# Attention in a fused transformer block: the last query block of a head pair turned by VectorE in squares and moved by transfers

## The chip, the core and the metric

The kernel runs on one core of a Trainium2 chip. The metric is device time in microseconds, the median of several executions. The engines are TensorE (PE: matmuls; PEld: loading of weights), VectorE (DVE), ScalarE (ACT), GpSimd (POOL) and SyncE (SP), which here only issues transfers. Each engine works through its own list in order, and semaphores join the lists. SBUF is the on-chip memory of 128 partitions, PSUM the memory that TensorE writes.

## The reference

One block of a transformer with adaptive layer norm: x is 4 x 1024 x 256; 16 heads of 64; then a top-2 mixture of 8 experts.

```python
h = _layernorm(x) * (1 + ca) + sa
kv = (h @ w_kv_down) @ w_kv_up ; k, v = kv[..., :HD], kv[..., HD:]
q = h @ w_q
att = einsum('bqhd,bkhd->bhqk', q, k) * HEAD_SIZE ** -0.5
att = softmax(where(causal, att, -inf))
y = einsum('bhqk,bkhd->bqhd', att, v) ; x = x + ga * (y @ w_out)
h = _layernorm(x) * (1 + cb) + sb
x = x + gb * ffn(h)          # 8 experts, the best 2 of each token, all in fp32
```

## The kernel before

There are four stages: an opening (layer norm, latent, values; until about 110 us), attention (to about 1183 us), the output projection with the routing of tokens, and the experts. The change touches attention.

Attention works on 32 pairs of heads (4 batches x 8 pairs). The body of pair n handles 16 units: unit u is query block u // 2 (128 queries) of head u % 2, against the u // 2 + 1 key blocks that the causal mask leaves. `both` writes out the bodies of the first two and last two pairs; the others are a hardware loop of two bodies. Within a body each engine has a fixed order:

- TensorE: for each u `score(u)` (L740), then `turn(u - 2)` (L751): the exponentials of unit u - 2 are turned, 128x128 block by block, by matmuls with the identity (L762), so that keys lie on partitions. After each odd u come the `values` (L766) of the query block two units back: for each key block and each of the two heads one matmul (L776) into bank p_y. So the turns of units 14 and 15 and the values of query blocks 6 and 7 of pair n stand in the first four units of the body of pair n + 1. `project` at u = 0, 2, 5, 7 computes the queries and keys of the next pair.
- VectorE: `maximum` (L862; it also copies the masked scores to SBUF), its half of the copies of turned blocks from PSUM (`take`, L883), `part_low` (L856), which makes the low part of the projected numbers, and `result` (L890), the copy of p_y.
- ScalarE: `exponent` (L818), its half of the copies (L836), `part_high`.
- SyncE: per pair it loads values (L653; it waits until the pair before is finished) and weights (L647, L648), issues 24 transfers within SBUF (L660) that lay out high and low parts of queries and keys of the next pair, and then sends the reciprocal row sums to memory and reads them back spread out (L679, L684).
- GpSimd: per pair, once the scales are there, it multiplies the result by them (L712) and stores it (L714).

Of the kernel before, what the change touches and what calls it, by code (L numbers as in the profile page):

```python
# [18 lines left out]
ALU = mybir.AluOpType  # L19
# [9 lines left out]
P = 128  # L29
# [94 lines left out]
def block_kernel(nc, x, wkd, wku, wq, wo, wg, gamma, beta, w1, b1, w2, b2, c, wmod, out):  # L124
    top = ExitStack()
    with top:
# [51 lines left out]
        with ExitStack() as mem:  # L178
# [11 lines left out]
            taken = {n: sem("a_" + n) for n in ("s_done", "max_done", "y_copied", "invT_copied", "pT_act", "pT_dve", "projected")}  # L190
# [366 lines left out]
ROUNDS = [(n + 3) // 4 for n in BLOCKS]  # L557
# [7 lines left out]
VALUES_LAG = 2  # L565
PROJECT_AT = (0, 2, 5, 7)
SCALES_AT = 11


def attend(nc, sb, sem, mem, shared, wq, wku, v_d, y_d, r_d, hT, latT, ident, causal, early_loads, early_tile):  # L570
# [17 lines left out]
    scales = cut.take(T)  # L588
    nmax = sb("a_nmax", [P, 2, UNITS], ctx=mem)
# [25 lines left out]
    QK = 12 * DMA  # L615
# [26 lines left out]

    def sync(sp):
# [6 lines left out]
        def load_values(n, k):  # L650
            p = n % PAIRS
            need(sp, pv_done, QT * (n - 1))
            sp.dma_start(vals[:, k, :, :], v_d[ds(column(n), T), ds(p * P, P)].rearrange("(j p) n -> p j n", p=P)).then_inc(v_ready[k], DMA)  # L653

        def lay_out(n, k, c):
# [5 lines left out]
            sp.wait_ge(low_done, 4 * n + 2 * c + 1)  # L661
            move(q_s[k][lo, 0, col], high[lo, 0, col])
            move(q_s[k][hi, 0, col], low[lo, 0, col])
            move(q_s[k][hi, 1, col], high[hi, 0, col])
            move(q_s[k][lo, 1, col], low[hi, 0, col])
            sp.wait_ge(low_done, 4 * n + 2 * c + 2)
            move(k_a[k][lo, 0, col], high[lo, 1, col])
            move(k_a[k][hi, 0, col], low[lo, 1, col])
            move(k_a[k][hi, 1, col], high[hi, 1, col])
            move(k_a[k][lo, 1, col], low[hi, 1, col])  # L670
# [16 lines left out]
        def body(n, k):  # L687
            if not is_last(n):
                load_values(n + 1, 1 - k)
            if not (isinstance(n, int) and n >= NP - 2):  # L690
                load_weights(n + 2, k)
            if not is_last(n):
                lay_out(n + 1, 1 - k, 0)
                lay_out(n + 1, 1 - k, 1)
# [10 lines left out]
        both(sp, body)  # L705
        spread_scales(NP - 1)

    def gpsimd(pool):
        def body(n, k):
            pool.wait_ge(y_copied, QT * (n + 1))  # L710
# [6 lines left out]
    def tensor(pe):  # L717
# [47 lines left out]

        def values(n, k, i):  # L766
# [6 lines left out]
            need(pe, y_copied, QT * n + i)  # L773
# [7 lines left out]
        def body(n, k):  # L781
            for u in range(UNITS):
# [3 lines left out]
                elif not is_first(n):  # L786
                    turn(n - 1, UNITS + u - LAG)
                if u % 2 == 1:
# [3 lines left out]
                    elif not is_first(n):  # L792
                        values(n - 1, 1 - k, QT + i)
# [9 lines left out]
        turn(NP - 1, UNITS - 2)  # L803
        values(NP - 1, 1, QT - 2)
        turn(NP - 1, UNITS - 1)
# [3 lines left out]
        values(NP - 1, 1, QT - 1)  # L809
# [826 lines left out]
```

## Time and profile before

| | |
|---|---|
| median of 3 runs | 1899.18 us (1895.98 to 1899.5) |
| the profiled execution | 1897.16 us |
| its span | 1895.1 us |
| TensorE busy in the span | 1805.0 us (95%) |
| VectorE, ScalarE, GpSimd busy | 58%, 44%, 22% |
| share of TensorE in the chain that ended last | 82% |
| layout transfers L660 | 768, 128 KB each |

In a timeline row stand the start, the duration, the engine, the line and the operation; a row of several instructions (x8) is merged. "Idle before" in brackets names what the engine waited for. SPq is SyncE's queue of transfers, and its duration is the issuing, not the moving. In the chain view each row is a piece of the chain that ended last, and its second number is what that piece added to the chain.

### The profile page before, as it was taken

The numbers are of one execution on the slowest core, as the hardware profiler recorded it, in microseconds if no ns is written. First come the engines' busy times: TensorE is split into PE (matmuls) and PEld (weight loads), VectorE is DVE, ScalarE is ACT, GpSimd is POOL, SyncE is SP. The second block draws the span as 40 slices with busy tenths as digits, with TensorE's granted clock in tenths as the row PEclk, the third lists the DMA queues.
The fourth block names the chain that finished last, engine by engine and source line by source line (L and its number), as shares of the span: only waits on it lengthen the run. The fifth ranks groups of instructions, "written<-read, shape, count | busy, mean of one in ns | idle before, by whom it ended". The sixth has DMA issues, their size and how long they took to land.

```text
span 1895.1 us, 46352 instructions
## 1 busy us (share of the span) xinstructions
PE 1805.0 (95%) x13484; PEld 1476.8 (78%) x13485; DVE 1096.2 (58%) x3469; ACT 832.6 (44%) x2023; POOL 419.1 (22%) x483
## 2 busy tenths in 40 slices
PE   6979999999999999999999999997399999999997
PEld 3437777777778777777778778886399999999997
DVE  4626666666667676666667675788433333333332
ACT  1326666666666666666666664222111111111111
POOL 1100101010010101010100101377533434343433
PEclk9989999999999999999999999999599999999999
DMA  4675575656656575756666565679677777788774
GB/s 154 250 210 130 135 174 131 165 135 162 150 145 160 137 170 126 171 141 157 144 152 160 137 161 148 207 232 322 236 190 195 199 196 200 200 195 201 190 195 115
DMA packets 240453, 330.56 MB, mean 174 GB/s; under 512 B 24256, under 2 KB 159276, under 8 KB 240272
## 3 DMA queue, kind: packets, MB, share of 16 engines
q1 hardware_dynamic: 213456, 279.54, 53.9%
q0 software_dynamic: 21312, 42.98, 11.6%
q10 hardware_dynamic: 5632, 7.40, 1.1%
q8 instruction: 25, 0.41, 0.1%
q14 instruction: 28, 0.23, 0.0%
HBM read 173.05 MB, written 57.03 MB: 121 GB/s over the span
## 4 chain that ended last, share of the span: by engine, by line
PE 82%; DVE 4%; DMA 2%; POOL 2%; issue 2%; SPq 1%; ACT 1%; DVEq 0%; POOLq 0%; ACTq 0%
PE p_s L747 16%; PE p_y L776 15%; PE p_t L762 13%; PE p_s L1516 13%; PE p_t L1527 13%; PE p_p L727 6%; PE p_p L730 3%; POOL expert_rows L1099 1%; PE p_t L1505 1%; PE p_s L1125 1%; DMA expert_rows<-again,c_posu 1%; DVE c_st L1240 1%; DMA again<-expert_rows 1%; DVE again L1325 1%; ACT again L1207 0%
## 5 line engine op out<-in xcount | busy, mean ns | idle before, releaser
L868 DVE CUSTOM_DVE_ANT_0 arena<-p_s,causal 128x640 f32<-128x640 f32 (+7 forms) x512 | 385.4, 753 | 302.9 <-issue 238.0
L747 PE MATMUL p_s<-qk 128*128 128x512 f32 (+2 forms) x1536 | 452.4, 404 | 1.0 <-DMA qk<-parts 1.0
L823 ACT ACTIVATE arena<-arena,a_nmax 128x640 f32<-128x640 f32 (+7 forms) x512 | 398.8, 779 | 62.4 <-DVE a_nmax L868 55.0
L747 PEld LDWEIGHTS p_s<-qk 128*128 128x128 f32 x1536 | 260.6, 190 | 111.4 <-issue 75.1
L762 PE MATMUL p_t<-ident,arena 128*128 128x128 f32 x2304 | 336.7, 273 | 0.1
L776 PE MATMUL p_y<-arena 128*64 128x128 f32 x4608 | 308.1, 278 | 2.3 <-DVE arena L890 2.3
L836 ACT COPY arena<-p_t 128x512 f32<-128x512 f32 (+3 forms) x448 | 191.4, 457 | 259.5 <-PE p_t L762 259.4
L762 PEld LDWEIGHTS p_t<-ident,arena 128*128 128x128 f32 x2304 | 272.4, 140 | 27.1 <-ACT arena L823 0.5
L712 POOL TENSOR_TENSOR arena<-arena 128x1024 f32<-128x1024 f32 x32 | 75.3, 2353 | 985.3 <-DMA arena<-row_scales 985.3
L776 PEld LDWEIGHTS p_y<-arena 128*64 128x64 f32 x4608 | 246.3, 136 | 45.1 <-issue 44.6
L1557 ACT ACTIVATE again<-p_s,channels 128x128 f32<-128x128 f32 x284 | 80.9, 368 | 456.0 <-PE p_s L1516 456.0
L1516 PEld LDWEIGHTS p_s<-again 128*128 128x128 f32 x2272 | 267.6, 194 | 6.2 <-DVE again L1571 1.4
L1516 PE MATMUL p_s<-again 128*128 128x128 f32 x2272 | 268.2, 277 | 2.0 <-issue 1.0
L1527 PE MATMUL p_t<-arena,again 128*128 x1136 | 257.4, 380 | 1.6 <-DVE again L1577 0.8
L1527 PEld LDWEIGHTS p_t<-arena,again 128*128 128x128 f32 x1136 | 210.6, 190 | 27.9 <-issue 2.5
L1486 POOL DMA_INDIRECT out_dram<-latT,e_name x71 | 113.7, 1601 | 307.7 <-DVE latT L1583 293.7
L883 DVE COPY arena<-p_t 128x512 f32<-128x512 f32 (+1 forms) x320 | 178.5, 591 | 4.4 <-PE p_t L762 0.6
L1571 DVE TENSOR_SCALAR again<-p_t,channels 128x128 f32<-128x128 f32 x142 | 51.8, 407 | 219.7 <-PE p_t L1505 219.7
L727 PE MATMUL p_p<-hT,a_wq 128*128 (+1 forms) x256 | 128.8, 627 | 7.9 <-DMA a_wk<-in_L_attn_w_kv_up_dram 6.5
L1125 PE MATMUL p_s<-again 128*128 128x256 f32 x512 | 115.3, 382 | 0.0
L1125 PEld LDWEIGHTS p_s<-again 128*128 128x128 f32 x512 | 95.7, 190 | 12.3 <-issue 0.3
L816 ACT CAST parts<-p_p 128x512 fp32r<-128x512 f32 x128 | 74.7, 584 | 68.7 <-PE p_p L727 64.4
(157 smaller groups left out, 1484.4 us busy)
## 6 DMA issues: line engine op xcount, KB each, us to landing
qk<-parts SPq DMA_DIRECT2D x768, 128.0 KB, 2.9
again<-in_L_ffn_W_dram SPq DMA_DIRECT2D x71, 1024.0 KB, 8.2
values<-b_v SPq DMA_DIRECT2D x32, 512.0 KB, 2.9
arena<-values SPq DMA_DIRECT2D x32, 512.0 KB, 4.2
arena<-row_scales SPq DMA_DIRECT2D x64, 256.0 KB, 4.1
attended<-arena POOLq DMA_DIRECT2D x32, 512.0 KB, 2.9
again<-attended SPq DMA_DIRECT2D x16, 1024.0 KB, 5.9
again<-expert_rows SPq DMA_DIRECT2D x71, 129.5 KB, 3.2
```

The lines of the kernel that those rows point to most:

```text
L727: mm = pe.matmul(p_p[:, :], w_q[:, k, kc, :], hT[:, kc, ds(at, 512)], start=(kc == 0), stop=(kc == KC - 1))
L747: mm = pe.matmul(p_s[h][:, at:at + w], q_s[k][:, h, i * P:(i + 1) * P], keys[:, h, at:at + w], start=(part == 0), stop=(part == 1))
L762: mm = pe.transpose(p_t[:, (at % 2) * 512 + (j % 4) * P:(at % 2) * 512 + (j % 4 + 1) * P], prob[:, u % 4, j * P:(j + 1) * P], ident[:, :])
L776: mm = pe.matmul(p_y[h * D:(h + 1) * D, 0:P], vals[:, k, j, h * D:(h + 1) * D], probT[:, i % 2, h, j, :], start=(j == 0), stop=(j == i), s ...
L823: act.activation(prob[:, u % 4, 0:w], scor[:, u % 2, 0:w], ACT.Exp, scale=-1.0, bias=nmax[:, k, u:u + 1], accum_out=rsum[:, k, u:u + 1]).t ...
L836: act.copy(probT[:, i % 2, h, 4 * r:4 * r + blocks, :].rearrange("p j c -> p (j c)"), p_t[:, (at % 2) * 512:(at % 2) * 512 + blocks * P]). ...
L868: dve.tensor_tensor_reduce(out=scor[:, h, 0:w], in0=p_s[h][:, 0:w], in1=causal[:, T - w:T], scale=-SCALE, scalar=3e38, op0=ALU.add, op1=AL ...
L883: dve.tensor_copy(probT[:, i % 2, h, 4 * r:4 * r + blocks, :].rearrange("p j c -> p (j c)"), p_t[:, (at % 2) * 512:(at % 2) * 512 + blocks ...
L1125: mm = pe.matmul(p_o[g % 2][:, j * C:(j + 1) * C], y_t[:, j // 2, a, (j % 2) * P:(j % 2 + 1) * P], w_o[:, a, :], start=(a == 0), stop=(a = ...
L1486: pool.indirect_dma_start(outf[:, :], bass.IndirectOffsetOnAxis(ap=name[:, j % 4, 0:1].bitcast(U32), axis=0), yo[:, j % 2, :], None, bound ...
L1516: mm = pe.matmul(p_h[k][:, f * P:(f + 1) * P], w1_t[:, k, c, f * P:(f + 1) * P], xT[:, c, :], start=(c == 0), stop=(c == KC - 1))
L1527: mm = pe.matmul(p_o[:, 0:C], hT[:, k, f, :], w_all[:, ds(e, 1), f * C:(f + 1) * C].rearrange("p a n -> p (a n)"), start=(f == 0), stop=(f ...
```

## The change

The last query block of a pair (units 14 and 15, 8 key blocks each) is no longer turned by TensorE. `turn_squares` on VectorE transposes the exponentials of one unit in 32x32 squares with one instruction, from `prob` into the new tile `pieces`. A square transpose leaves each square within its 32 partitions. So 16 transfers (`move_squares`) carry the squares of both heads from partition group a to group b, into the tile `spread`: 8 are issued by SyncE (a = 0, 1) and 8 by GpSimd (a = 2, 3), each with 32 partitions x 2 runs of 1 KB (64 KB). Then `last_values` does the 16 matmuls per pair of key blocks and heads from `spread`; on TensorE it stands after the turn in unit 6 of the next body, and `last_result` on VectorE ahead of the maximum of unit 7. GpSimd's eight transfers stand in its list behind a one-column operation that waits for the squares.

For SyncE the eight moves come first in a body, then the layouts, then values and weights, then the row scales. The layouts of queries and of one of the two key copies are joined, and so 16 transfers replace 24, with the same bytes. Buffers of the later routing plan move into a region that is free by then.

```diff
-ROUNDS = [(n + 3) // 4 for n in BLOCKS]
+BY_BLOCKS = UNITS - 2
+ROUNDS = [(n + 3) // 4 if u < BY_BLOCKS else 0 for u, n in enumerate(BLOCKS)]
+SQ = 32
+QUADS = P // SQ
+QL = QT - 1
+LAST_VALUES_AT = 6
...
+    def move_squares(eng, n, k, half_of):
+        if half_of == 0:
+            eng.wait_ge(squares_done, 2 * (n + 1))
+        else:
+            eng.wait_ge(squares_done, 2 * (n + 1))
+            eng.tensor_tensor(ready[:, :], ident[:, 0:1], ident[:, 0:1], ALU.mult)
+        for a in (2 * half_of, 2 * half_of + 1):
+            for b in range(QUADS):
+                eng.dma_start(spread[b * SQ:(b + 1) * SQ, :, a, :, :].rearrange("p h j q -> p h (j q)"),
+                              pieces[a * SQ:(a + 1) * SQ, :, b, :, :].rearrange("p h j q -> p h (j q)")
+                              ).then_inc(moved[k][half_of], DMA)
...
-            sp.wait_ge(low_done, 4 * n + 2 * c + 1)
-            move(q_s[k][lo, 0, col], high[lo, 0, col])
...
             sp.wait_ge(low_done, 4 * n + 2 * c + 2)
-            move(k_a[k][lo, 0, col], high[lo, 1, col])
...
+            move(qk[k][lo, 0:2, 0, col], parts[lo, 0, :, col])
+            move(qk[k][hi, 0:2, 0, col], parts[lo, 1, :, col])
+            move(qk[k][hi, 0:2, 1, col], parts[hi, 0, :, col])
+            move(qk[k][lo, 0:2, 1, col], parts[hi, 1, :, col])
...
         def body(n, k):
+            if not is_first(n):
+                move_squares(sp, n - 1, 1 - k, 0)
             if not is_last(n):
+                lay_out(n + 1, 1 - k, 0)
+                lay_out(n + 1, 1 - k, 1)
                 load_values(n + 1, 1 - k)
...
     def gpsimd(pool):
         def body(n, k):
-            pool.wait_ge(y_copied, QT * (n + 1))
+            move_squares(pool, n, k, 1)
+            pool.wait_ge(y_copied, QL * (n + 1))
+            pool.wait_ge(y_last, n + 1)
             pool.wait_ge(scales_in, 2 * DMA * (n + 1))
...
+        def last_values(n, k):
+            for m in range(2):
+                pe.wait_ge(moved[k][m], MOVES * (half(n, k) + 1))
+            pe.wait_ge(y_copied, QL * (n + 1) + (0 if is_last(n) else 1))
+            for j in range(QT):
+                for h in range(2):
+                    mm = pe.matmul(p_y[h * D:(h + 1) * D, 0:P].rearrange("p (a q) -> p a q", q=SQ),
+                                   vals[:, k, j, h * D:(h + 1) * D], spread[:, h, :, j, :],
+                                   start=(j == 0), stop=(j == QT - 1), skip_group_check=True)
+            mm.then_inc(last_done, 1)
...
+                if u == LAST_VALUES_AT and not is_first(n):
+                    last_values(n - 1, 1 - k)
...
+        def turn_squares(n, h):
+            dve.wait_ge(exp_done, UNITS * n + BY_BLOCKS + h + 1)
+            dve.transpose(pieces[:, h, :, :, :],
+                          prob[:, (BY_BLOCKS + h) % 4, :].rearrange("p (j b c) -> p b j c", b=QUADS, c=SQ)
+                          ).then_inc(squares_done, 1)
+        def last_result(n, k):
+            dve.wait_ge(last_done, n + 1)
+            dve.tensor_copy(yT[:, k, QL * P:], p_y[:, 0:P]).then_inc(y_last, 1)
...
+                if u == LAST_VALUES_AT + 1 and not is_first(n):
+                    last_result(n - 1, 1 - k)
                 maximum(n, k, u)
...
+                if u == 0 and not is_first(n):
+                    turn_squares(n - 1, 1)
+                if u == UNITS - 1:
+                    turn_squares(n, 0)
```

TensorE, kernel before, first units (0 to 3) of a body; p_s is a score, p_t a turn, p_y values, p_p a projection:

```order
L747 MATMUL p_s<-qk 128x256 x2
L762 MATMUL p_t<-ident,arena 128x128 x8
L727 MATMUL p_p<-hT,a_wq 128x512 x2
L747 MATMUL p_s<-qk 128x256 x2
L762 MATMUL p_t<-ident,arena 128x128 x8
L776 MATMUL p_y<-arena 64x128 x14
L747 MATMUL p_s<-qk 128x256 x2
L762 MATMUL p_t<-ident,arena 128x128
L730 MATMUL p_p<-latT,a_wk 128x512
L747 MATMUL p_s<-qk 128x256 x2
L762 MATMUL p_t<-ident,arena 128x128
L776 MATMUL p_y<-arena 64x128 x16
```

TensorE, changed kernel, the same units:

```order
L772 MATMUL p_s<-qk 128x256 x2
L752 MATMUL p_p<-hT,a_wq 128x512 x2
L772 MATMUL p_s<-qk 128x256 x2
L815 MATMUL p_y<-arena 64x128 x14
L772 MATMUL p_s<-qk 128x256 x2
L787 MATMUL p_t<-ident,arena 128x128
L755 MATMUL p_p<-latT,a_wk 128x512
L772 MATMUL p_s<-qk 128x256 x2
L787 MATMUL p_t<-ident,arena 128x128
```

The two rows of eight turns are gone, and so are the 16 rows of values behind unit 3. These stand now in unit 6, as the row that reads a_spread (TensorE, changed kernel, units 5 to 7):

```order
L815 MATMUL p_y<-arena 64x128 x2
L752 MATMUL p_p<-hT,a_wq 128x512 x2
L772 MATMUL p_s<-qk 128x512 x2
L787 MATMUL p_t<-ident,arena 128x128 x3
L798 MATMUL p_y<-a_spread,arena 64x128 x16
L772 MATMUL p_s<-qk 128x512 x2
L787 MATMUL p_t<-ident,arena 128x128 x3
L815 MATMUL p_y<-arena 64x128 x4
```

The wait for the moved squares is thus ahead of the score of unit 7.

GpSimd, kernel before, the pairs outside the loop, with the semaphores waited for:

```order
L712 TENSOR_TENSOR arena<-arena 128x1024 [waits a_scales_in,a_y_copied]
L714 DMA attended<-arena 128x1024 [waits a_scaled]
L712 TENSOR_TENSOR arena<-arena 128x1024 [waits a_scales_in,a_y_copied]
L714 DMA attended<-arena 128x1024 [waits a_scaled]
```

GpSimd, changed kernel, the same place:

```order
L662 TENSOR_TENSOR a_ready<-ident 128x1 [waits a_squares_done]
L665 DMA a_spread<-a_pieces 32x2x256 x8
L737 TENSOR_TENSOR arena<-arena 128x1024 [waits a_scales_in,a_y_last,a_y_copied]
L739 DMA attended<-arena 128x1024 [waits a_scaled]
L662 TENSOR_TENSOR a_ready<-ident 128x1 [waits a_squares_done]
L665 DMA a_spread<-a_pieces 32x2x256 x8
L737 TENSOR_TENSOR arena<-arena 128x1024 [waits a_scales_in,a_y_last,a_y_copied]
L739 DMA attended<-arena 128x1024 [waits a_scaled]
```

A pair's moves (L665) stand behind the multiplication and the store of the pair before it.

## Rows read from the trace of the kernel before

**Rows 1.** The page's chain that ended last, shares of the span by engine.

```profile
PE 82%; DVE 4%; DMA 2%; POOL 2%; issue 2%; SPq 1%; ACT 1%; DVEq 0%; POOLq 0%; ACTq 0%
```

**Rows 2.** Busy time by stretch: each engine, granted clock, DMA share, GB/s.

```profile
600.00:800.00 200.00, 200.00 (x1693) 156.68 (x1691) 134.47 (x442) 129.58 (x306) 17.61 (x12) 1.00 0.63 152
635.00:642.00 7.00, 7.00 (x64) 5.88 (x63) 5.68 (x17) 4.74 (x12) 0.00 (x0) 1.00 0.96 215
115.00:200.00 85.00, 79.46 (x562) 56.15 (x562) 47.84 (x127) 48.17 (x115) 3.18 (x2) 0.93 0.62 146
```

**Rows 3.** The chain over the first seven units of a body: start, length.

```profile
617.48 0.87 PE p_t L762 x8
618.35 1.72 PE p_p L727 x4
...
620.31 0.87 PE p_t L762 x8
621.18 1.68 PE p_y L776 x28
...
624.61 1.90 PE p_y L776 x32
...
630.59 0.33 PE p_t L762 x3
```

**Rows 4.** Timeline, TensorE: the first scores of two bodies that follow each other.

```profile
616.97 0.50 PE L747 MATMUL p_s<-qk 128*128 128x256 f32 x2
...
649.69 0.50 PE L747 MATMUL p_s<-qk 128*128 128x256 f32 x2
```

**Rows 5.** Timeline, VectorE and ScalarE at the boundary of two bodies.

```profile
614.86 1.22 DVE L868 CUSTOM_DVE_ANT_0 arena<-p_s,causal 128x1024 f32<-128x1024 f32 x1 [0.47 <-issue]
...
616.01 1.15 DVE L883 COPY arena<-p_t 128x512 f32<-128x512 f32 x2
616.21 1.15 ACT L823 ACTIVATE arena<-arena,a_nmax 128x1024 f32<-128x1024 f32 x1 [0.43 <-DVE a_nmax L868]
...
617.09 0.29 DVE L890 COPY arena<-p_y 128x128 f32<-128x128 f32 x1
...
617.52 0.28 DVE L868 CUSTOM_DVE_ANT_0 arena<-p_s,causal 128x128 f32<-128x128 f32 x1
```

**Rows 6.** Timeline, SyncE's queue and the VectorE copy that its row scales need.

```profile
628.53 15.55 SPq L660 DMA_DIRECT2D qk<-parts  x24
...
642.40 0.27 DVE L901 COPY a_rinvT<-p_p 16x128 f32<-16x128 f32 x1
...
644.28 0.43 SPq L679 DMA_DIRECT2D row_scales<-a_rinvT  x1
```

**Rows 7.** Timeline, GpSimd at the same boundary.

```profile
618.45 2.35 POOL L712 TENSOR_TENSOR arena<-arena 128x1024 f32<-128x1024 f32 x1 [29.08 <-DMA arena<-row_scales]
621.45 0.58 POOL L714 DMA_DIRECT2D attended<-arena  x1 [0.65 <-POOL arena L712]
```

**Rows 8.** Timeline, GpSimd in the routing stage: indirect transfers issued in a row.

```profile
1233.18 0.96 POOL L1099 DMA_INDIRECT expert_rows<-again,c_posu  x1 [0.30 <-issue]
1234.45 0.96 POOL L1099 DMA_INDIRECT expert_rows<-again,c_posu  x1 [0.30 <-issue]
```

**Rows 9.** The page's DMA issues: count, KB each, median us to landing.

```profile
qk<-parts SPq DMA_DIRECT2D x768, 128.0 KB, 2.9
...
arena<-values SPq DMA_DIRECT2D x32, 512.0 KB, 4.2
...
row_scales<-a_rinvT SPq DMA_DIRECT2D x32, 8.0 KB, 1.8
```

**Rows 10.** The chain at the end of attention.

```profile
1177.91 3.46 PE p_s L1125 x16
1181.37 1.90 PE p_y L776 x32
```

**Rows 11.** Timeline, GpSimd, the store of the last pair but one.

```profile
1174.68 0.58 POOL L714 DMA_DIRECT2D attended<-arena  x1 [0.30 <-POOL arena L712]
```

More of the change, by code:

```diff
@@ L588, in attend @@
     scales = cut.take(T)
+    pieces = sb("a_pieces", [P, 2, QUADS, QT, SQ], ctx=mem)
+    spread = sb("a_spread", [P, 2, QUADS, QT, SQ], ctx=mem)
+    ready = sb("a_ready", [P, 1], ctx=mem)
     nmax = sb("a_nmax", [P, 2, UNITS], ctx=mem)
@@ L614, in attend @@
     scaled = sem("a_scaled")
-    QK = 12 * DMA
+    squares_done = sem("a_squares_done")
+    moved = [[sem(f"a_moved{k}{m}") for m in range(2)] for k in range(2)]
+    last_done = sem("a_last_done")
+    y_last = taken["y_last"]
+    MOVES = QUADS * QUADS // 2 * DMA
+    QK = 8 * DMA
     NA, ND = ACT_BEFORE[NR], DVE_BEFORE[NR]
@@ L772, in values @@
             need(pe, pT_dve, ND * n + DVE_BEFORE[end])
-            need(pe, y_copied, QT * n + i)
+            need(pe, y_copied, QL * n + i)
+            if i == 1:
+                need(pe, y_last, n)
             for j in range(i + 1):
@@ L791, in body @@
                         values(n, k, i)
-                    elif not is_first(n):
-                        values(n - 1, 1 - k, QT + i)
+                    elif i == -2 and not is_first(n):
+                        values(n - 1, 1 - k, QL - 1)
+                if u == LAST_VALUES_AT and not is_first(n):
+                    last_values(n - 1, 1 - k)
                 if u in PROJECT_AT and not is_last(n):
@@ L802, in tensor @@
         early_tile(pe, 0)
-        turn(NP - 1, UNITS - 2)
-        values(NP - 1, 1, QT - 2)
-        turn(NP - 1, UNITS - 1)
+        values(NP - 1, 1, QL - 1)
         pe.wait_ge(invT_copied, NP - 1)
@@ L808, in tensor @@
         early_tile(pe, 1)
-        values(NP - 1, 1, QT - 1)
+        last_values(NP - 1, 1)
     def scalar(act):
@@ L820, in exponent @@
             act.wait_ge(max_done, UNITS * n + u + 1)
-            need(act, t_done, NR * n + FIRST_ROUND[u - 3] if u >= 4 else NR * (n - 1) + FIRST_ROUND[UNITS + u - 3])
+            if u >= 4:
+                act.wait_ge(t_done, NR * n + FIRST_ROUND[u - 3])
+            elif not is_first(n) and u < 2:
+                act.wait_ge(t_done, NR * (n - 1) + FIRST_ROUND[UNITS + u - 3])
+            elif not is_first(n):
+                act.wait_ge(squares_done, 2 * n + u - 3)
             act.activation(prob[:, u % 4, 0:w], scor[:, u % 2, 0:w], ACT.Exp, scale=-1.0,
@@ L842, in body @@
                     take(n, u - LAG)
-                elif not is_first(n):
-                    take(n - 1, UNITS + u - LAG)
                 exponent(n, k, u)
@@ L851, in scalar @@
         both(act, body)
-        take(NP - 1, UNITS - 2)
-        take(NP - 1, UNITS - 1)
     def vector(dve):
@@ L908, in body @@
                         result(n, k, i)
-                    elif not is_first(n):
+                    elif i < -1 and not is_first(n):
                         result(n - 1, 1 - k, QT + i)
+                if u == LAST_VALUES_AT + 1 and not is_first(n):
+                    last_result(n - 1, 1 - k)
                 maximum(n, k, u)
@@ L925, in vector @@
         both(dve, body)
+        turn_squares(NP - 1, 1)
         invert(NP - 1, 1)
         result(NP - 1, 1, QT - 3)
-        take(NP - 1, UNITS - 2)
         result(NP - 1, 1, QT - 2)
-        take(NP - 1, UNITS - 1)
         keep_scales(NP - 1)
-        result(NP - 1, 1, QT - 1)
+        last_result(NP - 1, 1)
     return sync, gpsimd, tensor, scalar, vector
@@ L1054, in early_loads @@
         for c in range(2):
-            sp.wait_ge(taken["qk_ready"][1][c], 12 * DMA * NP // 2)
+            sp.wait_ge(taken["qk_ready"][1][c], 8 * DMA * NP // 2)
         load(sp, 0)
```

39 lines of the change are left out of this document (11 added, 28 removed).

## The prediction, made before the changed kernel was run

> **What bounds the kernel now.** I read the page's chain first: 82% of the span is TensorE [rows 1]. Next the busy times by stretch: from 600 to 800 us TensorE is busy 200.00 of 200.00 us at a granted clock of 1.00, so in the attention stage a microsecond off TensorE's list is a microsecond off the kernel, unless a new wait takes its place [rows 2]. Last the chain and the timelines around one boundary between two head pairs, which is where the change works. The body of one pair starts with a score matmul at 616.97, the next at 649.69: a period of 32.72 us [rows 4]. All times below count from such a start (616.97 is 0). There are 32 pairs: 31 bodies finish the pair before them, and the last pair is finished behind the loop.
>
> **What leaves TensorE.** The 16 turns of units 14 and 15 stand in the chain with 0.87 us for each eight [rows 3]: 1.74 us a pair. The 32 value matmuls of the last query block (1.90 us) stay and move from the fourth unit of the next body to behind its seventh. Their moving operand is now four runs of 32 values with a stride; no row shows such a reading, so I take no change (bounds: nothing, or 1.90 us more at half rate; a gain is excluded, since the columns are the same). The seventh unit's turn begins in the old chain at 630.59 and takes 0.33, to 630.92, or +13.9; less the two eights and the moved 1.90 it ends at **+10.3**. That is when TensorE now asks for the moved squares. Copies off the lists of ScalarE and VectorE save nothing by themselves, as neither ends the chain.
>
> **When the squares are ready.** VectorE ends its last copies at 617.16. Then come the first square turn, the result copy (0.29), the maximum (0.28, about 0.36 with its read-out) and the second square turn [rows 5]. A square turn isn't in the trace. The nearest row by size is a 1024-wide pass, 1.22 us; the 512-wide copies at 0.57 each would give 1.15 for 1024, and two passes 2.4. I take 1.2: ready at 0.16 + 1.2 + 0.65 + 1.2 = **+3.2** (with 2.4: +5.6). ScalarE's last exponential ends at 617.36 [rows 5], before the second turn. VectorE's delay is hidden: ahead of score 2 TensorE has a projection of 1.72 and 28 value matmuls of 1.68 [rows 3], so it comes no earlier than +3.4, while maximum 0, which frees its bank, is done by +2.0; and two copies of 0.57 left the list.
>
> *A rule beside it.* The Trainium skill (Vector Engine (DVE) Microarchitecture Reference, 3.8) says the turning array passes one element a cycle and lane, as an ordinary pass does. By it the turn costs as the 1.22 us row does; half that rate would move the sum only through SyncE's half, as below.
>
> **SyncE's eight moves.** Its queue is free then: the row-scale transfers went out long before. It gives one layout transfer per 15.55 / 24 = 0.65 us [rows 6]. Eight moves: the last is issued at 3.2 + 7 x 0.65 = +7.8. Landing takes 1.8 us for 8 KB and 2.9 for a 128 KB layout [rows 9]; I take 2.5 for these 64 KB. SyncE's half lands at **+10.3**, just when it is asked for. With a turn of 2.4 us it would be +12.7.
>
> **GpSimd's eight moves decide.** They stand in its list behind the multiplication and the store of the pair before. The multiplication runs now from 618.45 for 2.35, the store is issued at 621.45 for 0.58 [rows 7]: GpSimd is free at **+5.1**, 1.9 us after the squares are ready. Does that move? It waits for the row scales, thus for SyncE. SyncE's 24 layouts ended at 644.08 and held the first row-scale transfer to 644.28, though VectorE had its operand ready at 642.67 [rows 6]. Now 16 transfers stand there. But the value and weight loads come just ahead of the row scales instead of at the head of the list, and a value load lands 4.2 us after its issue [rows 9], so the small transfer queues behind it. SyncE's arrival 1.6 us earlier is thus about used up; I take no shift. The bounds are 1.6 us earlier, and 1 to 2 us later if the DMA engines lag: they are at share 0.96 and 215 GB/s while layouts run [rows 2], against 202 GB/s issued, so eight layouts of 1.5 MB need about 7.3 us whatever their number.
> GpSimd then does a tiny operation (about 0.1, unshown; bounds 0 and 0.75) and goes to its first transfer, for which the gap behind an operation was 0.65 or, outside the loop, 0.30: first issue at +5.6. Eight direct transfers in a row aren't shown. Below, the store's own 0.58 plus the 0.06 that SyncE leaves would give 0.64 apart; above, the indirect sends stand 1.27 apart (0.96 and a gap of 0.30 [rows 8]). With the store's 0.58 and that gap it is 0.88. I take 0.76, nearest to the store row. Last issue 5.6 + 7 x 0.76 = +10.9, landed 2.5 later: **+13.4**.
>
> *A rule beside it.* The Trainium skill (DMA: Bandwidth & Descriptors, Rules for kernel authors) advises against handing transfers to several engines for bandwidth, as all use the same 16 DMA engines and only issue time is saved, and wants small transfers joined, since under 64 KB overhead is most of the cost. It speaks against this change: sixteen pieces of 64 KB. Its fit (Anatomy of one DMA) of 2.0 us plus bytes over 436 GB/s gives an estimate of 2.15 us of landing; with that for my 2.5 the total would be 11 us lower.
>
> **The sum.** TensorE waits 13.4 - 10.3 = 3.1 us in each body, against 1.74 saved: +1.36 us x 31 = +42 us. Nothing covers this wait, since TensorE's list is in order and full. Late stages of the period move with it, so it does not shrink by itself.
> The end of the loop: there the old chain has a tile of 3.46 at 1177.91 and the last values at 1181.37 [rows 10]. Without the turns these could start near 1179.5. VectorE has the squares about 3.2 us after its last copies (near 1173.3), but GpSimd stores pair 30 first (issue 1174.68, 0.58 [rows 11]); its moves go 1175.8 to 1181.1 and land at 1183.6: 2.2 us later than before. Then +2.
> The start: behind the second projection chunk the first score waited for eight layouts; it still does, so 0 (1 us more if the wider ones take longer). The experts' buffers that move into a freed region cost nothing, since the same operations run in the same order.
> Together +44 on a span of 1895.1; with the 2.1 us that lie around the profiled span (1897.16) it makes 1941, and since that run was 2.0 below the median of 1899.18, I say **1942**.
>
> **Rivals.**
> - *All squares land in time.* If GpSimd issues 0.45 us apart and starts at +5.2, and the landing is 1.8, they land at 5.2 + 3.2 + 1.8 = +10.2. Then only the savings remain: 31 x 1.74 = 54, and 1.9 at the end, thus 1895.1 - 56 + 4.1 = about 1843. For it: a short static transfer may cost less than the store, and SyncE's half is about on time. Against it: GpSimd is at its store until +5.1 in the rows. In between, a wait of 1.0 saves 0.74 x 31 = 23 and gives 1895.1 - 23 + 2 + 4.1 = 1878.
> - *Break-even.* A wait of 1.6 to 1.8, within the noise (a measurement here can tell about 0.2%, or 4 us, from no change).
> - *Dearer than forecast.* This is the slow side's tail, with one place, GpSimd's queue, and three prices: 1.27 us between issues instead of 0.76 adds 7 x 0.51 = 3.6 us a pair, 110 in all (2050). DMA engines behind with the layouts put the scales, and so GpSimd, 1 us later: +31 (1973). Square turns of 2.4 us give readiness at +5.6 and add 0.5 a pair, 16 in all. It begins to matter as soon as GpSimd's last landing passes +13.4.
> - *The clock.* From 115 to 200 us, with TensorE idle for 5.5 of 85 us, the granted clock is 0.93 [rows 2]; a wait in every pair could bring that back. 7% of 31 us is 2.2 a pair, about +68 (2010). Against it: after 200 us it is 1.00, and most of those early us may be its first rise.
> - *The change doesn't do what it says.* The new order drops both eights of turns and puts the last values between the seventh and eighth unit; so this is excluded.
>
> **Chances.** The forecast (waits from 1.9 to 4.5 us) 0.42; dearer, clock with it, 0.18; break-even 0.07; in time or nearly so 0.33. So slower by over 0.2% 0.60, same 0.07, faster 0.33. The range must reach to the in-time case at 1843 and some way into the dearer one: 1838 to 2000. The forecast's own range, from 0.64 to 0.88 between issues (0.84 us a pair either way, 26 us) and with no more, is 1916 to 1968.
>
> **What would show it.** Right: TensorE idle about 3 us in each body just ahead of the matmuls that read the moved squares, released by a transfer that GpSimd issued; period 34.1 us; GpSimd's eight issues beginning about 5.6 us after the body's start and about 0.76 apart; square turns of 1.2 us. Wrong: no such idle time (period 31.0), or SyncE's transfers landing last, or waits elsewhere, as on VectorE's maxima. The step I trust least is the spacing of GpSimd's issues, then the moment at which the row scales free it.

## The result, and the profile after

The changed kernel takes **2107.01 us** (median of 4 runs, 2102.54 to 2108.7), the kernel before 1898.65 us beside it (4 runs, 1895.98 to 1899.5). The ratio is 1.1095, with a 95% interval of 1.1079 to 1.1112: slower by 208 us. The forecast was 1942, slower by 42, in a range of 1838 to 2000. The sign held, the size was too small by a factor of nearly five, and the time lies outside the range.

The page of the changed kernel: busy times, the chain that ended last by engine, the group of matmuls that read the moved squares, and the moves of the squares (count, KB each, median us to landing).

```profile
PE 1823.7 (87%) x12972; PEld 1472.9 (70%) x12973; DVE 1121.3 (53%) x3469; ACT 798.6 (38%) x1959; POOL 561.8 (27%) x771
...
PE 34%; DMA 19%; SPq 14%; POOL 11%; issue 10%; DVE 5%; ACT 1%; POOLq 0%; DVEq 0%; ACTq 0%
...
L798 PE MATMUL p_y<-a_spread,arena 128*64 128x128 f32 x1024 | 112.1, 409 | 184.8 <-DMA a_spread<-a_pieces 184.8
...
a_spread<-a_pieces SPq DMA_DIRECT2D x256, 64.0 KB, 2.1
a_spread<-a_pieces POOLq DMA_DIRECT2D x256, 64.0 KB, 3.9
```

TensorE's share of the chain fell from 82% [rows 1] to 34%. These rows nearly close the account. Before, TensorE was busy for 1805.0 us. Without the turns (32 x 1.74 = 55.7) that would be 1749.3, but it is 1823.7, with the same work: 74.4 us are matmuls that ran slower. It waits 184.8 us for moved squares. So 184.8 + 74.4 - 55.7 = 203.5 of the 208 us. Of the slower part 49 us are the value matmuls that read the squares: 112.1 busy, where 32 pairs at 1.97 us, 63.0, would do. The 1.97 is the timeline's figure for the same 32 matmuls in the kernel before; the chain [rows 3] counts only what they added, 1.90:

```profile
624.54 1.97 PE L776 MATMUL p_y<-arena 128*64 128x128 f32 x32
```

One body, from its first score at 622.86 (the rows of before that answer are [rows 4 to 7]; columns: start, us, engine, line, operation, count, idle time before in brackets). Times written with + count from 622.86.

```profile
622.86 0.50 PE L772 MATMUL p_s<-qk 128*128 128x256 f32 x2
...
624.52 1.24 DVE L927 STREAM_TRANSPOSE a_pieces<-arena 128x1024 f32<-128x1024 f32 x1
625.78 5.91 SPq L665 DMA_DIRECT2D a_spread<-a_pieces  x8
626.27 2.37 POOL L737 TENSOR_TENSOR arena<-arena 128x1024 f32<-128x1024 f32 x1 [30.22 <-DMA arena<-row_scales]
...
629.34 0.60 POOL L739 DMA_DIRECT2D attended<-arena  x1 [0.70 <-POOL arena L737]
...
630.22 4.25 POOL L665 DMA_DIRECT2D a_spread<-a_pieces  x8
631.82 8.84 SPq L686 DMA_DIRECT2D qk<-parts  x8
...
632.90 0.49 PE L787 MATMUL p_t<-ident,arena 128*128 128x128 f32 x3
...
639.10 3.68 PE L798 MATMUL p_y<-a_spread,arena 128*64 128x128 f32 x32 [5.71 <-DMA a_spread<-a_pieces]
```

TensorE asks for the squares at 633.39 (+10.5). GpSimd is busy with pair n - 1 until 629.94 (+7.1), its eight moves go out from +7.4, and the last lands just ahead of 639.10 (+16.2). In the meantime SyncE has sent the first layouts of the next pair, from 631.82.

Busy time by stretch of the same body: PE, PEld, DVE, ACT, POOL, then granted clock, DMA share, GB/s.

```profile
622.00:633.00 11.00, 10.90 (x81) 7.12 (x78) 7.55 (x27) 7.01 (x21) 5.95 (x9) 1.00 0.52 148
633.00:639.00 6.00, 0.39 (x4) 0.15 (x2) 1.51 (x5) 1.51 (x4) 1.47 (x3) 0.89 1.03 235
639.00:643.00 4.00, 3.90 (x33) 3.58 (x34) 0.18 (x1) 0.00 (x0) 0.00 (x0) 0.50 0.72 159
643.00:645.00 2.00, 2.00 (x13) 1.28 (x12) 1.14 (x5) 0.30 (x1) 0.00 (x0) 0.62 0.00 0
645.00:662.00 17.00, 17.00 (x147) 14.06 (x145) 12.72 (x37) 11.49 (x25) 0.00 (x0) 1.00 0.56 135
```

Two things are new. While TensorE waits, the DMA engines are full, at 235 GB/s. And after the wait TensorE's granted clock is 0.50, thus 1.2 instead of 2.4 GHz: the 32 value matmuls take 3.68 us instead of 1.97, and the clock is back at 1.00 by 645.

The chain between two waits shows why the wait stays in every body (start, length, piece; the eight pieces of L686 are one half of the layouts, four transfers of 256 KB and then four of 128 KB, and end at 615.88):

```profile
608.73 0.62 SPq L686
...
609.40 0.62 SPq L686
...
610.06 0.70 SPq L686
...
610.81 1.37 SPq L686
...
612.23 1.19 SPq L686
...
613.46 1.14 SPq L686
...
614.64 0.60 SPq L686
...
615.28 0.60 SPq L686
...
618.15 2.94 DMA row_scales<-a_rinvT
...
622.04 4.16 DMA arena<-row_scales
...
626.27 2.38 POOL arena L737
...
630.22 3.32 POOL a_spread L665 x7
...
633.93 4.94 DMA a_spread<-a_pieces
...
639.10 3.70 PE p_y L798 x32
```

It is a loop: late values, late projection of unit 7, late second half of the layouts, behind them the value and weight loads, behind those the row scales, then GpSimd's multiplication and store, its moves, and again late values. It runs through TensorE only for a short piece.

### The profile page after: what moved, and what is told of

It is laid out like the page before. It is cut to its first block, busy times and chain, and to the rows that moved or that the text cites. A ratio compares the mean times of both kernels' runs of the same rounds, so it can differ in the third digit from the quotient of the medians.

```text
span 2100.9 us, 45111 instructions
## 1 busy us (share of the span) xinstructions
PE 1823.7 (87%) x12972; PEld 1472.9 (70%) x12973; DVE 1121.3 (53%) x3469; ACT 798.6 (38%) x1959; POOL 561.8 (27%) x771
## 4 chain that ended last, share of the span: by engine, by line
PE 34%; DMA 19%; SPq 14%; POOL 11%; issue 10%; DVE 5%; ACT 1%; POOLq 0%; DVEq 0%; ACTq 0%
PE p_s L1563 12%; PE p_t L1574 12%; SPq L686 10%; DMA a_spread<-a_pieces 7%; DMA arena<-row_scales 6%; PE p_y L798 5%; POOL a_spread L665 5%; DMA row_scales<-a_rinvT 5%; POOL arena L737 3%; PE p_s L772 1%; POOL expert_rows L1145 1%; SPq L705 1%; DVE parts L897 1%; SPq L679 1%; SPq L673 1%
## 5 line engine op out<-in xcount | busy, mean ns | idle before, releaser
L787 PE MATMUL p_t<-ident,arena 128*128 128x128 f32 x1792 | 276.1, 277 | 2.9
L798 PE MATMUL p_y<-a_spread,arena 128*64 128x128 f32 x1024 | 112.1, 409 | 184.8 <-DMA a_spread<-a_pieces 184.8
L1563 PEld LDWEIGHTS p_s<-again 128*128 128x128 f32 x2272 | 267.5, 193 | 6.4 <-issue 1.4
L815 PE MATMUL p_y<-arena 128*64 128x128 f32 x3584 | 245.9, 279 | 1.0 <-DVE arena L939 1.0
L787 PEld LDWEIGHTS p_t<-ident,arena 128*128 128x128 f32 x1792 | 216.2, 142 | 40.6 <-issue 14.5
L798 PEld LDWEIGHTS p_y<-a_spread,arena 128*64 128x64 f32 x1024 | 101.0, 219 | 192.2 <-issue 190.4
L815 PEld LDWEIGHTS p_y<-arena 128*64 128x64 f32 x3584 | 192.0, 137 | 40.2 <-issue 36.0
L878 ACT COPY arena<-p_t 128x512 f32<-128x512 f32 (+3 forms) x384 | 156.6, 434 | 151.0 <-PE p_t L787 151.0
L665 POOL DMA_DIRECT2D a_spread<-a_pieces x256 | 136.5, 540 | 6.0 <-issue 5.3
L921 DVE COPY arena<-p_t 128x512 f32<-128x512 f32 (+3 forms) x256 | 137.2, 567 | 0.0
```

What stands on the lines that cost most here:

```text
L665: eng.dma_start(spread[b * SQ:(b + 1) * SQ, :, a, :, :].rearrange("p h j q -> p h (j q)"), pieces[a * SQ:(a + 1) * SQ, :, b, :, :].rearran ...
L787: mm = pe.transpose(p_t[:, (at % 2) * 512 + (j % 4) * P:(at % 2) * 512 + (j % 4 + 1) * P], prob[:, u % 4, j * P:(j + 1) * P], ident[:, :])
L798: mm = pe.matmul(p_y[h * D:(h + 1) * D, 0:P].rearrange("p (a q) -> p a q", q=SQ), vals[:, k, j, h * D:(h + 1) * D], spread[:, h, :, j, :], ...
L815: mm = pe.matmul(p_y[h * D:(h + 1) * D, 0:P], vals[:, k, j, h * D:(h + 1) * D], probT[:, i % 2, h, j, :], start=(j == 0), stop=(j == i), s ...
L878: act.copy(probT[:, i % 2, h, 4 * r:4 * r + blocks, :].rearrange("p j c -> p (j c)"), p_t[:, (at % 2) * 512:(at % 2) * 512 + blocks * P]). ...
L1563: mm = pe.matmul(p_h[k][:, f * P:(f + 1) * P], w1_t[:, k, c, f * P:(f + 1) * P], xT[:, c, :], start=(c == 0), stop=(c == KC - 1))
```

## The experiments

The theory after the result: *TensorE waits because GpSimd's moves are issued behind the work on the pair before and land slowly among the layouts; a second price is the clock, which falls in this wait.* Rivals: the clock is the main price; the joined layouts are; GpSimd's place in the list is; or the scheme itself, squares turned and moved, is too slow wherever it stands.

### Ask later: `values_at_8` and `values_at_10`

```diff
-LAST_VALUES_AT = 6
+LAST_VALUES_AT = 8        # the second kernel: 10
```

The waits on p_y and on its copy are renumbered for the new place. Nothing else changes.

> One edit: the last values stand in unit 8 of the next body instead of unit 6 (behind the projection of unit 7). Theory A (the loss is TensorE's wait for GpSimd's half of the moves, and this wait holds back the projection of unit 7, the second half of the layouts and so the row scales that free GpSimd): in the changed kernel the request is at +10.5 us of the body and the last landing at +16.2. Now the request is 3.6 us later (+14.1), and the layouts no longer stand behind it, so GpSimd's store goes at about +4.5 and the last square lands at about +14.3: hardly a wait, period about 31.2 us, total 1850 to 1880. Rival B (the moves are late against the squares whatever stands where): the request moves 3.6 us, the landing stays at +16.2, wait 2.1 and the clock partly down: about 1940. Rival C (the strided reading or the matmuls themselves are the loss): about 2100.

1895.3 us, ratio 0.9991 (0.9977 to 1.0004): as fast as before, 212 us faster than the changed kernel. It is 15 us above the range that Theory A gave and 45 below Rival B's figure. TensorE waits now and then (the kernel with the values in unit 8, start and length as above):

```profile
824.68 1.97 PE L798 MATMUL p_y<-a_spread,arena 128*64 128x128 f32 x32 [1.76 <-DMA a_spread<-a_pieces]
```

Behind an idle time of 1.76 us the 32 matmuls take 1.97, so the clock has not fallen. From 600 to 1000 us five such waits add up to 10.4 us, the longest 4.5, where the changed kernel has eleven of 65.0 us.

> One edit to the changed kernel: the last values in unit 10, SyncE's order and the wide layouts unchanged. Theory A: in unit 8 the last squares landed at about +15.7 us against a request at +13.9; in unit 10 the request is at +17.3, behind every landing. No wait, period 31.0, about 1845, with GpSimd as late as in the unit-8 version. Rival B' (GpSimd's lateness costs also by other ways, as VectorE's copy that waits for the store): 1870 or more.

1869.65 us, ratio 0.9855 (0.984 to 0.987). One wait of 1.1 us for squares is left from 600 to 1000 us. The 1845 of Theory A was missed by 25 us all the same, and Rival B' named the figure: without that wait a body still does not get back all of the 1.74 us. In the same stretch TensorE is idle for 6.2 us (393.80 busy of 400), 3.4 of them in eight waits of the projection for VectorE's parts. So the place of the request alone decides between 11% slower and 1.5% faster: the squares come too late for unit 6, not too late for the body.

### Free the scales: `scales_first`

SyncE's order in a body was moves, layouts, values, weights, row scales. It becomes:

```diff
                 lay_out(n + 1, 1 - k, 0)
-                lay_out(n + 1, 1 - k, 1)
-                load_values(n + 1, 1 - k)
             if not (isinstance(n, int) and n >= NP - 2):
                 load_weights(n + 2, k)
+            if not is_last(n):
+                lay_out(n + 1, 1 - k, 1)
...
                 spread_scales(n - 1)
+            if not is_last(n):
+                load_values(n + 1, 1 - k)
```

> One edit, SyncE's order within a body: moves, first layouts, weights, second layouts, row scales, values (instead of moves, layouts, values, weights, row scales). The same transfers. Theory A: the row scales go 1.8 us earlier and land about 1 us sooner, being behind no value load, so GpSimd multiplies, stores and starts its moves 2.8 us earlier; the wait falls from 5.7 to about 2.9 and the clock loss shrinks with it: about 1975. Rival B (landing is set by the layouts that crowd the DMA engines, not by when GpSimd starts): about 2090.

1936.07 us, ratio 1.0208 (1.0165 to 1.0251): 171 us of the 208 come back, though the values stay in unit 6, and 39 more than Theory A expected. The kernel with this order:

```profile
733.89 4.25 POOL L665 DMA_DIRECT2D a_spread<-a_pieces  x8
...
738.54 7.12 SPq L686 DMA_DIRECT2D qk<-parts  x8
...
741.70 1.97 PE L800 MATMUL p_y<-a_spread,arena 128*64 128x128 f32 x32 [1.70 <-DMA a_spread<-a_pieces]
```

The wait is 1.70 instead of 5.71, and the clock stays up in this body. Two things are better at once. GpSimd is free earlier: its first move goes out 4.5 us after the body's first score (729.43) instead of 7.4. And its moves now go out ahead of the layouts instead of among them. What ends the wait here is no longer GpSimd's half, as the chain shows:

```profile
737.04 0.71 SPq L665
...
737.80 3.78 DMA a_spread<-a_pieces
```

It is SyncE's last move, issued 0.74 us ahead of the first layout, and it still takes 3.78 us to land; from 300 to 1000 us SyncE's half ends the wait in 14 of 21 bodies. The last move is issued 2.7 us earlier in the body than in the changed kernel (+8.4 instead of +11.1) and lands in 1.2 us less: together about the 4.0 us by which this wait is shorter. The next run takes the landing by itself.

### No layouts beside the moves: `layouts_held`

```diff
                 move_squares(sp, n - 1, 1 - k, 0)
+                if not is_last(n):
+                    sp.wait_ge(moved[1 - k][1], MOVES * (half(n - 1, 1 - k) + 1))
```

This is put into the changed kernel, in the old order. SyncE starts the layouts only when GpSimd's moves have landed.

> One edit to the changed kernel: SyncE gives its first layouts only after GpSimd's moves have landed. Theory D (crowded DMA engines make 4.9 us of the last landing; at the end of attention, with no layouts about, it took 3.5): the landing falls to 2.5 to 3.5, the wait by 1.4 to 2.4 us and the clock's loss with it, the second layouts wait for the projection anyway: 2030 to 2060. If the landing has its length from GpSimd's own queue: 2100 to 2115.

1990.26 us, ratio 1.0488 (1.047 to 1.0506). The body that answers to the one above, and its stretch of waiting:

```profile
725.62 0.50 PE L774 MATMUL p_s<-qk 128*128 128x256 f32 x2
...
733.14 4.27 POOL L665 DMA_DIRECT2D a_spread<-a_pieces  x8
...
738.88 6.53 SPq L686 DMA_DIRECT2D qk<-parts  x7
...
739.00 2.46 PE L800 MATMUL p_y<-a_spread,arena 128*64 128x128 f32 x32 [2.85 <-DMA a_spread<-a_pieces]
```

```profile
736.00:739.00 3.00, 0.15 (x3) 0.01 (x1) 1.51 (x5) 1.29 (x3) 1.41 (x3) 1.00 0.52 139
```

GpSimd's first move goes out at +7.5, as late as in the changed kernel, and the last is issued at 736.9. But in the chain its landing takes 1.90 us instead of 4.94 (1.89 to 2.09 in the bodies from 300 to 1000 us, against 4.37 to 5.46), so it does not owe its length to GpSimd's own queue. The DMA engines are at 0.52 while TensorE waits, where they were full. So about 3.0 us of landing, half of the wait, come from the layouts sent beside the moves. The clock falls less (2.46 for the 32 matmuls here instead of 3.68; in other bodies anything from 1.97 to 3.68). Together that is 117 us, or 3.8 a body, where 47 to 77 were expected. What stays, a wait of 2.85 here and about 3.0 on average, is GpSimd's late start.

### Without the clock's fall: `busy_wait` and `busy_wait_half`

```diff
+            for _ in range(48):        # the second kernel: 26
+                pe.matmul(p_y[:, 0:P], ident[:, :], ident[:, :], start=True, stop=True, skip_group_check=True)
             for m in range(2):
                 pe.wait_ge(moved[k][m], MOVES * (half(n, k) + 1))
```

TensorE does useless matmuls into p_y while it waits; the first of the last values overwrites them.

> One edit: ahead of the wait for the moved squares TensorE does 48 matmuls of the identity with itself (about 0.11 us each, 5.3 us) into bank p_y, which the last values overwrite. Nothing is awaited earlier or later. Theory A with the clock (the wait is 5.7 us and the granted clock falls behind it to 0.50, so the 32 last value matmuls take 3.6 instead of 1.9 us, and the next ones 0.9 more): the squares land as before, the clock stays at 1.00, 2.6 us a body come back, about 2027. If the slow matmuls come from reading with a stride: no gain, 2107, and their mean stays near 3.6 us for 32.

2213.73 us, ratio 1.1672 (1.1641 to 1.1702). The filler was mis-sized: one fp32 matmul stands as two records and costs twice what I had reckoned.

```profile
639.70 10.88 PE L795 MATMUL p_y<-ident 128*128 128x128 f32 x96
650.51 1.97 PE L800 MATMUL p_y<-a_spread,arena 128*64 128x128 f32 x32
```

10.88 us of filler replace a wait of 5.7, so the total says nothing on the clock. But the second row shows two things: no wait is left, and the 32 strided value matmuls take 1.97 us at the full clock, exactly what the unstrided ones take in the kernel before.

> As the filled wait, with 26 matmuls of the identity instead of 48, since each fp32 one takes 2 x 0.113 us: 5.9 us of filling for a wait of 5.7. The moves land as in the changed kernel. If the clock's fall behind the wait is worth 2.6 us a body: 2020 to 2035. If the values' 3.6 us in the changed kernel had another cause: 2107.

2066.51 us, ratio 1.0891 (1.0868 to 1.0914): 40 us faster than the changed kernel, with more work on TensorE. From 600 to 1000 us its granted clock is 1.00:

```profile
600.00:1000.00 400.00, 395.22 (x3303) 314.50 (x3302) 243.36 (x770) 214.19 (x513) 76.93 (x113) 1.00 0.63 157
```

In the changed kernel it is 0.92 there. The filler (5.9 us) is about as long as the wait that it stands in, and the body shrinks by about 1.3 us (40 / 31); a total of 2020 to 2035 us was expected. The clock probably costs more than that, since the filler takes some of it back: only three of some eleven bodies in this stretch still wait for squares, 2.8 us in all, so in the others the filler outlasts the landing. The account above has 2.4 (74.4 / 31). The clock is thus a real second price and not the main one; its size is known only to lie somewhere about these two.

### The joined layouts: `layouts_24`

```diff
-            move(qk[k][lo, 0:2, 0, col], parts[lo, 0, :, col])
...
+            move(q_s[k][lo, 0, col], high[lo, 0, col])
+            move(k_a[k][lo, 0, col], high[lo, 1, col])
```

Twenty-four transfers of 128 KB again, as before; the rest as in the changed kernel.

> One edit undone: the layouts in 24 transfers of 128 KB as before the change, all else as in the changed kernel. Theory D (the wide layouts of 256 KB fill the DMA engines just when GpSimd's moves are under way, hence 4.9 us to landing instead of 2 to 3): moves land 1.9 us earlier, about 2040. Theory A without it (bytes count, not the number): the second half of the layouts takes 12 x 0.65 = 7.8 us where it took 7.5, about 2115.

2082.34 us, ratio 1.0979 (1.095 to 1.1008): 25 us faster than with 16, between the two figures expected. In its chain from 300 to 1000 us GpSimd's last landings take 3.4 to 4.5 us instead of 4.4 to 5.5. Twelve layouts of 128 KB take SyncE 7.5 us to issue, and the eight that replace them 7.15 (chain above, 608.73 to 615.88), so joining saves SyncE next to nothing, and here the landings between are slower with it. Where hardly anything waits for the squares it is the other way round and small: with the new SyncE order and the values in unit 8, 16 layouts give 1867.13 (0.9836, 0.9821 to 0.985) and 24 give 1871.05 (0.9861, 0.9844 to 0.9877), 0.2% more. Both are some 20 us above the 1845 and 1848 expected: a body there takes about 31.5 us, not 31.0. Those two kernels, with what was said ahead of them:

> Both edits: SyncE's order with the row scales ahead of the value load, and the last values in unit 8. Theory A: GpSimd's first move goes at +4.5 us of the body (as with the scales first alone), its last at +8.3, it lands within 4 us at about +12.3; the request is at +13.9, so no wait is left and the period is 32.7 - 1.74 = 31.0 us: about 1845. Rival F (there is another cost of about 1 us a body that the wait has covered, for example VectorE's 2.5 us of square turns at the boundary): about 1875.

> Scales first and last values in unit 8, but layouts in 24 transfers. Theory A: SyncE has 24 + 8 issues of 0.65 us and the second half of the layouts takes 7.8 us where the wide ones took 7.2 to 7.5; GpSimd is some 0.5 us later, its landings 1 us shorter as the DMA engines are less crowded: no wait either, equal to the version with wide layouts within 0.5%, about 1848. Rival D (joining the layouts is worth something): 1 to 2% slower than that version.

### GpSimd's list turned round: `moves_first`

```diff
         def body(n, k):
-            move_squares(pool, n, k, 1)
+            if not is_last(n):
+                move_squares(pool, n + 1, 1 - k, 1)
             pool.wait_ge(y_copied, QL * (n + 1))
```

GpSimd moves the squares of pair n + 1 ahead of the multiplication and the store of pair n. (The moves of pair 0 stand ahead of the loop, and the tile of the one-column operation gets a second column.)

> One edit to the changed kernel: GpSimd issues its eight moves of a pair ahead of the multiplication and store of the pair before, not behind them. Theory A (GpSimd's place behind the scales is the cause): its first move goes when the squares are ready, at about +3.3 instead of +7.4, and its last lands at about +11. But the store of the pair before goes 4.5 us later, to +10.7, and lands near +13.7, and VectorE's first result copy of the body waits for it, and TensorE for that: a wait of about 3.4 us stays, from the store instead of the squares: about 2000. Rival B (landing crowded by the layouts decides): the squares still land past +15, 2080 or more.

2132.35 us, ratio 1.1237 (1.1217 to 1.1256): slower than the changed kernel, and 130 us above what Theory A expected. If GpSimd's place alone were the cause, this would have cured it.

```profile
720.26 4.26 POOL L665 DMA_DIRECT2D a_spread<-a_pieces  x8
...
727.61 0.60 POOL L742 DMA_DIRECT2D attended<-arena  x1 [0.70 <-POOL arena L740]
...
734.35 0.29 DVE L942 COPY arena<-p_y 128x128 f32<-128x128 f32 x1 [9.13 <-DMA attended<-arena]
734.70 3.68 PE L801 MATMUL p_y<-a_spread,arena 128*64 128x128 f32 x32 [7.03 <-DVE arena L942]
```

The moves go out 7 us ahead of the store, land in 2.3 us (median of the page, 3.9 in the changed kernel), and nobody waits for them any more. But the store is now issued among the layouts, at 727.61, and holds VectorE's copy until 734.35: 6.7 us (median of the page 6.3, where the page before has 2.9). Theory A had let it land within 3 us. Until it has landed, VectorE can't copy a result into the same buffer, and TensorE needs p_y. The wait has changed its owner and become longer: 7.03 instead of 5.71.

### The version that results: `sf10`, and SyncE alone

`scales_first` together with the values in unit 10:

> Scales first and last values in unit 10. In the version with unit 8 most bodies take 31.4 us, a few 33 to 35, where GpSimd's list of moves has a gap of 2.7 us. Theory A: 3.4 us more of slack take in most of those: 8 us less, about 1860. If they come from elsewhere: 1867.

**1858.16 us, ratio 0.9792 (0.978 to 0.9805)**: 2.1% faster than before and the best of all. All of its attention in one row, and the end of it:

```profile
200.00:1140.00 940.00, 933.05 (x7836) 716.38 (x7834) 673.88 (x2116) 595.33 (x1428) 224.58 (x335) 1.00 0.79 192
```

```profile
1140.86 3.68 PE L800 MATMUL p_y<-a_spread,arena 128*64 128x128 f32 x32 [3.59 <-issue]
```

The body is 31.25 us long (24 bodies between the first scores at 256.86 and 1006.93 us), against 32.72 before [rows 4]: 1.47 of the 1.74 us of turns are saved, 1.47 x 31 = 46 us. At the end 3.59 us of waiting and a slow clock for 32 matmuls give about 5 back, and the first score stands at 132.39 us instead of 128.19, 3 of the 4 later us from first layouts that begin at 123.05 instead of the changed kernel's 119.83; why they do is not known, and in the other changed kernels that moment also lies anywhere from 119.8 to 123.5. The saved turns of the last pair give 2 more: 46 - 5 - 4 + 2 = 39. The difference measured is 39 us (1897.53 beside it).

The last kernel takes GpSimd out of it: all 16 moves on SyncE.

```diff
-        for a in (2 * half_of, 2 * half_of + 1):
+        for a in range(QUADS):
...
-            move_squares(pool, n, k, 1)
```

> As the last one, but all sixteen moves are issued by SyncE and none by GpSimd. SyncE has 16 x 0.65 = 10.4 us of them from +2.9, lands the last at +15.8, ahead of the request at +17.3; its first layouts start at +13.3 and end near +20.5, the second end near +28, so row scales go 4 us later, which delays GpSimd's store only. Theory A: no wait, equal to the shared version, about 1860. Rival: SyncE's queue with 32 issues, 16 of them wide, runs over (about 10.4 + 15 + 5 of 31.4 us) and layouts or scales come late: 1880 to 1920.

1906.2 us, ratio 1.0043 (1.0028 to 1.0058), so 48 us slower than with GpSimd's half: the rival's range, not Theory A's 1860.

```profile
719.03 11.13 SPq L661 DMA_DIRECT2D a_spread<-a_pieces  x16
...
730.31 7.12 SPq L682 DMA_DIRECT2D qk<-parts  x8
730.38 1.10 PE L752 MATMUL p_p<-latT,a_wk 128*128 x2 [0.64 <-DVE parts L894]
```

Sixteen issues take SyncE 11.13 us, and everything behind them in its queue shifts: the first layouts begin at 730.31. TensorE is then held in small pieces (0.64 here, for VectorE's parts, whose buffer the layouts read; elsewhere for the value load, up to 1.3), not by the squares. So in this kernel the sharing between two engines is worth its place, once the row scales go out ahead of the value load.

Taken together: the theory stands, with two corrections. The landing among the layouts is as large a part of the wait as GpSimd's late start (about 3.0 and 2.85 us), and the start can't be had by turning GpSimd's list round. The rival that the scheme is too slow as such has fallen (1858 and 1870 us), though no version reached the period of 31.0 that the turns alone would give. How a transfer is slowed by others was only seen as a landing time; whether it queues by engine, by ring or by SBUF port stays open.

## Why the prediction was wrong, point by point

The steps that failed are two terms of the sum a body. The landing of GpSimd's last move was put at 2.5 us and took 4.94, and the clock's fall was kept out of the sum, as a rival, and cost 2.4. GpSimd's later start and its closer issues were missed too, but cancel.

- **What bounds, and where the wait would be**: right. The time is lost in attention, ahead of the matmuls that read the squares, released by a transfer of GpSimd's.
- **Savings of 1.74 us**: the 16 turns are gone, but even the kernels in which nothing waits for squares win only 1.1 to 1.5 of it. **The strided reading for nothing**: right (1.97 us at full clock, with or without the stride). The request at +10.3 was +10.5.
- **Squares ready at +3.2**: they are at 625.76, +2.9. A turn takes 1.235 us, predicted 1.2, beside 1.22 for a plain pass of the same width [rows 5]. The Trainium skill (Vector Engine (DVE) Microarchitecture Reference, 3.8) says that the turning array keeps up one element a cycle and lane. The trace agrees in so far as the turn costs what the plain pass does.
- **SyncE's eight moves**: issued in 5.91 us, 0.74 apart instead of 0.65. They didn't decide in the changed kernel.
- **GpSimd free at +5.1: missed.** I took no shift of the row scales and had bounded it by 1 to 2 us later. The multiplication begins at +3.4 instead of +1.5. The scales' first transfer goes out 4.7 us ahead of the body (618.15) instead of 5.4 [rows 4, 6], and takes 2.94 us instead of 1.8 [rows 9] behind the loads: 0.7 + 1.15 = 1.9. The layouts do end earlier, 7.0 us ahead of the next body instead of 5.6, but then SyncE issues the value and weight loads until 618.1. These 2.2 us of issuing have no term in the prediction; the small transfer's queueing was named, and set equal to the gain without a row for its size.
- **Spacing of 0.76: missed the other way.** It is 0.53 (4.25 / 8), below even my lower bound of 0.64. So the last issue came at +11.1, where +10.9 was predicted: two misses of about 1.7 us that cancel, by luck.
- **Landing of 2.5: missed.** It is 4.94, after SyncE's layouts started in the middle of GpSimd's moves. I took the price of a transfer from medians of one kernel [rows 9] and reckoned layouts and moves each by itself, although the rows gave the DMA engines at share 0.96 [rows 2]. With 4.94 in the sum the squares land at +15.8 and the wait is 5.5 instead of 3.1; the one measured is 5.7, 2.6 us a body more than forecast, 81 us. By the fit of the Trainium skill (DMA: Bandwidth & Descriptors, Anatomy of one DMA) the landing is an estimate of about 2.15 us; the run with the layouts held shows 1.90, the changed kernel more than double the estimate, so here the measurement decides. The warning of the Trainium skill (DMA: Bandwidth & Descriptors, Rules for kernel authors), that issuing from a second engine adds no bandwidth and saves issue time only, since all use the same 16 DMA engines, bears on the same place. The trace agrees: the engines are full, at 235 GB/s, while TensorE waits, and what the second engine is worth is issue time (11.13 us for all sixteen on SyncE).
- **The clock: priced as a rival, and true together with the forecast.** I gave 2.2 us a body if a wait in every pair brought it down; it is 2.4 (74.4 / 31). I had treated as alternatives what adds up: the wait that cost most, 5.7 us, was also one behind which the clock fell. That 2.2 is so near is luck, as it was scaled from the 85 us at the start of attention.
- **The sum a body**: -1.74 saved + 5.7 wait + 2.4 clock = 6.4, and 31 x 6.4 = 197 of 208. Most of the rest is that the body shown waits less than the average one (184.8 / 31 = 6.0 us).
- **End and start**: predicted +2 and 0. TensorE waits 1.27 us for the squares of the last pair. The start is 0.9 us later (129.10 against 128.19).
- **The range**: its upper end held one dear cause at a time. Landing and clock together are 81 + 74 us on top of 1942, thus 2097. (Added up with the 4.1 us that its rivals use, the forecast itself would read 1943; that changes nothing.)

## What to carry to other kernels

When a change hands a transfer to an engine's queue, follow that queue back round the period and ask which transfers are in flight beside it: the same 64 KB landed in 2.1 us (median) from SyncE, ahead of the layouts, and in 3.9 from GpSimd, among them; with the layouts held, GpSimd's last one took 1.9. If a wait in each period is long, add what the clock costs; the two can come together. And a scheme that looks lost may need only a later consumer: four units later on TensorE's list turned 11% slower into 1.5% faster, and a reordered SyncE queue made it 2.1%.

## What the runs showed of the hardware

- GpSimd issued its 64 KB moves every 0.53 us, closer than the 0.58 of its store and without the gap of 0.30 between its indirect transfers [rows 8]. About twice in a run there is a pause of 2.7 us within the eight, as in this body of the changed kernel, where TensorE then waited 8.39 us (timeline):

```profile
708.45 1.10 POOL L665 DMA_DIRECT2D a_spread<-a_pieces  x2
...
712.25 3.15 POOL L665 DMA_DIRECT2D a_spread<-a_pieces  x6 [2.69 <-issue]
```

  What makes it is open.
- SyncE's time for an issue did not go by the size of the transfer alone. In the chain above the first three layouts of 256 KB take 0.62 to 0.70 us, the fourth 1.37, the next two, of only 128 KB, 1.19 and 1.14, and the last two 0.60. All eight together, 1.5 MB in 7.15 us, make about 220 GB/s. So it looks as if the issues were held to the rate of the transfers once enough of them were under way; that was not tried apart.
- TensorE's granted clock was 0.50 after 5.7 us of idle time in an otherwise full stage, 0.72 over the 3 us behind an idle time of 2.85, and it did not fall after 1.7 or 1.8.
